# Holding GpSimd's low halves back until the first gated kernel is ready, with constants on the scalar queue, other image parts and more warm-up matmuls

## The chip, the cores and the metric

The kernel runs on one Trainium2 chip, as one program on all 8 cores. Each core takes 2 of the 16 samples; nothing passes between cores. The metric is the device time of one execution in microseconds (us), that of the slowest core.

## What is computed

```python
def block(x, ...):                              # x: 16 x 32 x 96 x 96, float32
    x = x + L0_conv(gn(x))                      # gn: each channel of each sample normalised on its own
    return x + L1_conv(gn(x))

def L0_conv(x):
    pooled = x.mean(axis=(-2, -1))
    gate = softmax(pooled @ gate_w.T + gate_b)  # 7 experts, one gate vector a sample
    kw1 = einsum('be,eoihw->boihw', gate, experts_w1) + conv1_w
    kb1 = gate @ experts_b1 + conv1_b           # kw2, kb2 in the same way
    out1 = relu(conv3x3(x, kw1) + kb1)          # every sample has its own kernels
    return x + conv3x3(out1, kw2) + kb2

def L1_conv(x):                                 # 2D Fourier modes -16..16, mixed over channels
    X = einsum('bcnm,in,jm->bcij', x, Px_f, Pt_f)
    out = einsum('bcij,coij->boij', X, R)
    return real(einsum('boij,in,jm->bonm', out, Px_i, Pt_i))
```

## The kernel before

A core works on its two samples s = 0 and 1 one behind the other. An image lies with 4 rows x 32 channels on the 128 partitions and 24 groups of 4 rows of 96 pixels along them (`xin`). Each engine runs an order that is written out by hand at the end of its block, and semaphores join them.

**Head.** SyncE issues the image of sample 0 in three parts (`load_x`, cut at the group numbers in `XP`), then the float constants (`cst`: identity, sums, ones, 200 KB), the small biases and gate weights (`sml`, 15 KB), the experts (`wx`, both convolutions), the image of sample 1, and the mode weights (`corn`) with the Fourier tables. VectorE's `prep_stats(0)` takes six batch statistics (L682, 4 groups each) as the parts land, waits for the constants and aggregates (L686). TensorE sums over partitions (`stats`), VectorE makes the scale and the gates (`prep_norm`, `gate_logits`, `gates`).

**High and low halves.** The convolutions run in float16 pairs. ScalarE writes the normalised image in float32 (`norm`) and its float16 high half (`g_b[:,0]`, L445), in four quarters of 6 groups for sample 0. GpSimd's `g_low(0, n)` (L354) subtracts to get the low half of quarter n. `g_a` holds a row-shifted copy: ScalarE's `copy_ga` (L451) writes half of the partitions for the quarters 0, 2 and 3, VectorE's (L711, L712) the rest.

**Gated kernels.** For convolution 1 of sample 0 VectorE blends the 8 experts itself with seven `blend_first(e)` (L770, one scalar_tensor_tensor each). The weights' scale needs their largest value over all partitions: `largest_weights`, `largest_bias`, a small TensorE matmul (L1294), `scales(0)` and `scales(1)`, a second small matmul (L1297, signals `wabs_all`), and `scales(2)`, which waits for it. Then `weights_high` (L788, L777, L779, L780; signals `kw1_done` 1) and `weights_low` (L793 and the same copies; `kw1_done` 2). For convolution 2 GpSimd blends: `gated_kernels(1, 0)` (L360, a product over all 8 experts) and `blend(1, 0)` (L366 to L368, three sums).

**Convolutions.** `conv1(k, s)` for k = 0 to 4 (5 groups each) takes 9 steps of two matmuls with 480 columns; the last 3 need the low weights. It waits for `ga_done`, the copies of the quarters it touches. In the middle of `conv1(3, 0)` stands `stats(1)`, which needs `prep_stats(1)` of VectorE. ScalarE's `relu` makes the outputs (it needs `biases`), GpSimd's `o_low` (L375) their low halves, VectorE's `copy_ob` (L801, L802) the shifted copy, and `conv2(0, 0)` needs `copy_ob` of k = 0 and 1 and the second kernel's weights. In the middle of `conv2(1, 0)` stands `logits(1)`, for which VectorE waits in `gate_logits(1)` (L716).

VectorE's order on sample 0, from the gates on: `blend_first` 0, 1, `scales` 0, `blend_first` 2, `scales` 1, `blend_first` 3, 4, `copy_ga(0,0)`, `blend_first` 5, `scales` 2, 3, `blend_first` 6, `weights_high`, `scales` 4, `weights_low`, `copy_ga(0,1)`, `scales` 5, 6, `biases`, `copy_ga(0,2)`, `copy_ga(0,3)`, `prep_stats(1)`, then the second kernel's `weights_high` and `weights_low`, and `copy_ob` 0, 1, 2.

`warm(n, ps)` (L1070) is n matmuls of 128x512 float16 into a bank that nobody reads.

Of the kernel before, what the change touches and what calls it, by code (L numbers as in the profile page):

```python
# [41 lines left out]
G = H // R  # L42
# [47 lines left out]
def conv_fourier_kernel(nc, x, corners, weights, small, consts, tables, x2_dram, out):  # L90
    with ExitStack() as ctx:
        def sb(name, shape, dtype=F32):
            return ctx.enter_context(nc.sbuf_tensor(name, shape, dtype))

        def sem(name):
            return ctx.enter_context(nc.semaphore(name))


        cst = sb("cst", [P, N32])
        tab = sb("tab", [P, N16], F16)  # L100
        sml = sb("sml", [P, 2 * EB + 2 * E])
# [73 lines left out]
        fw = bank[5:7]  # L175
# [26 lines left out]
        def const(name, rows=P):  # L202
            a, b = F32_CONSTS[name]
            return cst[0:rows, a:b]
# [16 lines left out]
        const_ld, tab_ld, weights_ld, zeroed = sem("const_ld"), sem("tab_ld"), [sem("weights_ld0"), sem("weights_ld1")], sem("zeroed")  # L221
# [13 lines left out]
        bias_done, kw1_done, kw2_done, r_done = sem("bias_done"), sem("kw1_done"), sem("kw2_done"), sem("r_done")  # L235
# [28 lines left out]
        OPARTS = [len(output_parts(k)) for k in range(NCH)]  # L264
        HG = G // 2
        XG = G // 3
        XP = (0, 8, 16, G)
        TG = G // TCH
        QG = G // 4
        QUARTERS = tuple((QG * n, QG * n + QG) for n in range(4))  # L270
# [17 lines left out]
        def store_out(eng, a, b):  # L288

            by_pool = sum(m < S * b for m in FINAL_POOL)  # L290
            eng.wait_ge(out_done, S * b - by_pool)
            if by_pool > 0:
                eng.wait_ge(out_pool, by_pool)
            at = slice(2 * W * a, 2 * W * b)
            eng.dma_start(out.rearrange("n s (q o) m -> n (s q) (o m)", q=2)[:, :, at],
                          results.rearrange("n s (q x) -> n (s q) x", q=2)[:, :, at]).then_inc(out_st, 16)
# [3 lines left out]
        @block.sync  # L300
        def _(sp):
            def load_x(s):
                for h in range(XCH):
                    sp.dma_start(xin[:, s, XP[h]:XP[h + 1]], x[s, :, XP[h]:XP[h + 1]]).then_inc(x_ld[s][h], 16)

            load_x(0)
            sp.dma_start(cst[:], consts).then_inc(const_ld, 16)
            sp.dma_start(sml[:], small).then_inc(const_ld, 16)
            for v in range(2):
                sp.dma_start(wx[:, v], weights[:, v]).then_inc(weights_ld[v], 16)  # L310
            load_x(1)
            for k in range(4):
                a, b = KR * k, KR * k + KR if k < 3 else K1
                for v in range(2):
                    sp.dma_start(corn[:, v, a:b], corners[v, :, a:b]).then_inc(corner_ld[k], 16)
                if k == 0:
                    sp.dma_start(tab[:], tables).then_inc(tab_ld, 16)

            for s in range(S):

                sp.wait_ge(x2_done, NCH * s + NCH - (NPOOL if s > 0 else 0))
                if s > 0:
                    sp.wait_ge(x2_pool, NPOOL)
                for r in range(R):
                    sp.dma_start(x2_dram[s, r::R].rearrange("g c m -> c g m"), xin[C * r:C * r + C, s]).then_inc(x2_st[s], 16)
            for s in range(S):
                sp.wait_ge(x2_st[s], 16 * R)
                sp.wait_ge(c2_ps, NCH * S)
                sp.dma_start(res[s].rearrange("n q o m -> n (q o m)"), x2_dram[s].rearrange("n c m -> n (c m)")).then_inc(res_ld[s], 16)
            for a, b in OUT:  # L330
                store_out(sp, a, b)
            sp.wait_ge(out_st, 16 * len(OUT))

        @block.gpsimd
        def _(pool):
# [9 lines left out]
            def step(ins):  # L345

                count["step"] += 1
                ins.then_inc(pool_step, 1)
                pool.wait_ge(pool_step, count["step"])

            def g_low(s, n):
                pool.wait_ge(gh_done, len(GN[0]) * s + n + 1)
                a, b = GN[s][n]
                nc.gpsimd.tensor_tensor(g_b[:, 1, a:b, 1:W + 1], norm[:, a:b], g_b[:, 0, a:b, 1:W + 1], ALU.subtract).then_inc(gl_pool, 1)  # L354

            def gated_kernels(v, s):

                pool.wait_ge(gate_done, s + 1)
                pool.wait_ge(weights_ld[v], 16)
                step(nc.gpsimd.tensor_tensor(gated, wx[:, v], gate[:, s].unsqueeze(2).to_broadcast([P, EB, DX * C]), ALU.mult))  # L360

            def blend(v, s):

                if s > 0:
                    pool.wait_ge((kw1_done, kw2_done)[v], 2 * s)
                step(nc.gpsimd.tensor_tensor(gated[:, 0:4], gated[:, 0:4], gated[:, 4:8], ALU.add))  # L366
                step(nc.gpsimd.tensor_tensor(gated[:, 0:2], gated[:, 0:2], gated[:, 2:4], ALU.add))
                nc.gpsimd.tensor_tensor(kwacc[:, v], gated[:, 0], gated[:, 1], ALU.add).then_inc(blended, 1)  # L368

                pool.wait_ge(blended, 2 * s + v)  # L370
# [22 lines left out]

            pool.wait_ge(zeroed, CLEARED)
            g_low(0, 0)
            g_low(0, 1)
            gated_kernels(1, 0)
            g_low(0, 2)
            g_low(0, 3)
            blend(1, 0)  # L400
            for k in range(NCH - 1):
                o_low(k, 0)
# [28 lines left out]
        def _(act):  # L431
# [135 lines left out]
            def final_copy(k):  # L567
# [3 lines left out]
                ps = zc_ps[S * k % 5][0:H, 0:4 * W]  # L571
                nc.scalar.mul(out_copies[:, n], ps, dsc[0:H, 3:4]).then_inc(out_copy, 1)  # L572

            act.wait_ge(zeroed, CLEARED)
            nc.scalar.activation(unread[:], stat[:, 0:1], ACT.Exp)
            normalise(0, 0)
# [73 lines left out]
        def _(dve):  # L650
# [26 lines left out]
            def prep_stats(s):  # L677
                flat = xin[:, s].rearrange("p g m -> p (g m)")
                for k in range(6):
                    if 4 * k in XP:  # L680
                        dve.wait_ge(x_ld[s][XP.index(4 * k)], 16)
                    ins = nc.vector.bn_stats(bst[:, k, :], flat[:, 384 * k:384 * k + 384])  # L682
# [381 lines left out]
        def _(pe):  # L1064
            PAIRS = ((0, 0), (0, 1), (1, 0))

            def warm(n, ps):

                for _ in range(n):
                    nc.tensor.matmul(ps[:], cst[:, 0:P // 2].bitcast(F16), cst[:, 0:256].bitcast(F16), start=True, stop=True)  # L1070
# [14 lines left out]
            def conv1(k, s, midway=None):  # L1085
                if k == 0:
                    pe.wait_ge(kw1_done, 2 * s + 1)
                a, b = groups(k)
                parts = sum(start < b for start, _ in GA[s])
                if s == 0:  # L1090
                    pe.wait_ge(ga_scalar, sum(n < parts for n in GA_SCALAR))
                pe.wait_ge(ga_done, len(GA[0]) * s + parts)
                if s > 0:
                    pe.wait_ge(x2_done, NCH * (s - 1) + k + 1)
                conv(k, s, (CG, b - a), cv[k], w1s, w1n, g_a, g_b, kw1_done, c1_ps, midway)
# [16 lines left out]
            def logits(s):  # L1112
                pe.wait_ge(gate_rhs, s + 1)
                nc.tensor.matmul(lg_ps, const("ones"), gwp[:], start=True, stop=True).then_inc(gate_sum, 1)
# [174 lines left out]
            pe.wait_ge(const_ld, 32)  # L1289
            stats(0)  # L1290
            logits(0)
            warm(3, fw[0])
            pe.wait_ge(wabs_rows, 1)
            nc.tensor.matmul(small_ps[0:3, P:2 * P], wabs[:], const("ident"), start=True, stop=True).then_inc(wabs_row, 1)  # L1294
            warm(2, fw[0])
            pe.wait_ge(wabs_one, 1)
            nc.tensor.matmul(small_ps[:, 2 * P:2 * P + 3], const("ones", 3), wone[:, 1:4], start=True, stop=True).then_inc(wabs_all, 1)  # L1297
            warm(6, fw[0])
            conv1(0, 0)
            conv1(1, 0)  # L1300
            conv1(2, 0)
# [164 lines left out]
```

## Time and profile before

| what | us |
|---|---|
| median of 2 runs (152.52 and 153.58) | 153.05 |
| the profiled execution | 153.2 |
| its span on the slowest core (core 4) | 151.3 |
| spans of the eight cores | 146.3 to 151.3 |

| engine, core 4 | busy us | share of the span |
|---|---|---|
| TensorE matmul (PE) | 100.8 | 67% |
| VectorE (DVE) | 116.6 | 77% |
| ScalarE (ACT) | 78.9 | 52% |
| GpSimd (POOL) | 48.2 | 32% |

The slices of the page show who is busy when, each digit a tenth of a slice of 3.8 us:

```profile
PE   0012645999189930797566999996098993699960
DVE  3358999999984999999999879996039679568670
ACT  3004992097513992079526799997046293132620
POOL 4000894036500899109337350550000000000540
PEclk9999999999956996599999999999559999689998
DMA  4999999999991000000591002978950000002485
```

VectorE has hardly a pause from 8 us to about 84 us. PEclk is the clock that TensorE was granted. A line of the timeline reads: start, duration, engine, line, operation, output<-inputs, shape, how many were merged, and in brackets how long the engine had been idle before it and what ended that.

### The profile page before, as it was taken

How to read it: one execution, taken by the hardware profiler on the slowest of the kernel's cores; microseconds unless marked ns; L12 is line 12 of the kernel's file. 1: busy time of each engine (PE TensorE's matmuls, PEld its weight loads, DVE VectorE, ACT ScalarE, POOL GpSimd, SP SyncE). 2: the span in 40 equal slices, each digit the busy share in tenths (PEclk: the TensorE clock that was granted, in tenths of full speed). 3: DMA queues.
4: the chain of work that ended last, by engine and by line, in shares of the span. 5: the costliest groups of instructions: out<-in, count | busy, mean ns of one | idle time of the engine just before them, and what ended most of it. 6: DMA issues, size and time to landing. Idle time of an engine off the chain costs nothing.

```text
span 151.3 us, 3421 instructions; the slowest of 8 cores (146.3 to 151.3 us)
## 1 busy us (share of the span) xinstructions
PE 100.8 (67%) x1366; PEld 70.0 (46%) x1366; DVE 116.6 (77%) x297; ACT 78.9 (52%) x129; POOL 48.2 (32%) x59
## 2 busy tenths in 40 slices
PE   0012645999189930797566999996098993699960
PEld 0011021456045520363333467996097881688850
DVE  3358999999984999999999879996039679568670
ACT  3004992097513992079526799997046293132620
POOL 4000894036500899109337350550000000000540
PEclk9999999999956996599999999999559999689998
DMA  4999999999991000000591002978950000002485
GB/s 126 177 312 272 345 323 326 338 313 331 340 331 43 0 0 0 0 4 2 97 186 33 4 0 55 188 115 224 245 121 0 9 4 0 0 4 65 147 246 173
DMA packets 11648, 20.81 MB, mean 138 GB/s; under 512 B 6832, under 2 KB 9264, under 8 KB 10416
## 3 DMA queue, kind: packets, MB, share of 16 engines
q1 hardware_dynamic: 11632, 20.59, 48.1%
q8 instruction: 11, 0.18, 0.5%
q14 instruction: 5, 0.04, 0.1%
HBM read 15.87 MB, written 4.72 MB: 136 GB/s over the span
## 4 chain that ended last, share of the span: by engine, by line
DVE 51%; PE 27%; issue 9%; DMA 5%; ACT 3%; POOL 1%; SPq 1%; DVEq 0%
PE bank L1081 6%; PE bank L1265 5%; DMA xin<-in_x 5%; DVE w2n L777 4%; PE bank L1130 4%; DVE g_a L712 4%; DVE kwacc L770 3%; PE bank L1146 3%; DVE bst L818 3%; DVE o_room L801 3%; DVE bst L682 3%; PE bank L1125 3%; DVE o_room L802 2%; DVE w1n L777 2%; DVE xin L809 2%
## 5 line engine op out<-in xcount | busy, mean ns | idle before, releaser
L1081 PE MATMUL bank<-g_a,w1s 128*64 128x480 f16 x90 | 23.0, 420 | 11.2 <-DVE xin L809 9.3
L1081 PE MATMUL bank<-o_room,w2n 128*64 128x480 f16 (+1 forms) x90 | 21.5, 394 | 4.8 <-DVE o_room L802 4.8
L1082 PE MATMUL bank<-g_b,w1n 128*64 128x480 f16 (+1 forms) x90 | 22.3, 412 | 0.0
L1082 PE MATMUL bank<-o_room,w2s 128*64 128x480 f16 (+1 forms) x90 | 21.5, 395 | 0.0
L1081 PEld LDWEIGHTS bank<-g_a,w1s 128*64 128x64 f16 x90 | 10.9, 124 | 20.7 <-DVE w1s L780 10.4
L375 POOL TENSOR_TENSOR o_room<-o_room 128x480 f16<-128x480 f32 (+3 forms) x16 | 12.4, 774 | 22.0 <-ACT o_room L473 21.3
L471 ACT ACTIVATE o_room<-bank,kb,wsc 128x480 f32<-128x480 f32 (+2 forms) x12 | 8.0, 680 | 17.9 <-PE bank L1082 17.9
L428 POOL TENSOR_TENSOR o_room<-t_hl,o_room 96x384 f32<-96x384 f32 x4 | 4.0, 996 | 40.6 <-ACT t_hl L572 40.5
L1081 PEld LDWEIGHTS bank<-o_room,w2n 128*64 128x64 f16 x90 | 10.1, 118 | 13.7 <-issue 8.0
L438 ACT ACTIVATE norm<-xin,nrm 128x576 f32<-128x576 f32 (+1 forms) x6 | 6.1, 1020 | 15.7 <-DVE nrm L694 15.7
L354 POOL TENSOR_TENSOR g_b<-norm,g_b 128x576 f16<-128x576 f32 (+1 forms) x5 | 7.4, 1479 | 14.0 <-ACT g_b L445 13.7
L1082 PEld LDWEIGHTS bank<-g_b,w1n 128*64 128x64 f16 x90 | 10.9, 125 | 1.0
L1265 PE MATMUL bank<-tab,norm 128*64 128x192 f16 x96 | 7.9, 288 | 3.7 <-issue 3.7
L1082 PEld LDWEIGHTS bank<-o_room,w2s 128*64 128x64 f16 x90 | 10.1, 118 | 0.0
L682 DVE BATCH_NORM_STATS2 bst<-xin 128x6 f32<-128x384 f32 x12 | 5.9, 548 | 4.9 <-DMA xin<-in_x 4.9
L473 ACT ACTIVATE o_room<-bank,kb,wsc 128x480 f16<-128x480 f32 (+3 forms) x16 | 9.5, 606 | 0.1
L925 DVE SCALAR_TENSOR_TENSOR g_a<-bank,g_b 128x384 f16<-128x384 f32 x8 | 4.5, 558 | 5.5 <-ACT g_b L565 5.5
L565 ACT ACTIVATE g_b<-bank 128x384 f16<-128x384 f32 x8 | 3.9, 491 | 9.0 <-PE bank L1265 9.0
L1212 PE MATMUL bank<-corn,u 128*32 128x128 f32 x272 | 8.2, 274 | 0.5 <-DVE u L866 0.5
L1130 PE MATMUL bank<-tab,g_b 128*128 128x192 f16 x64 | 8.5, 247 | 0.0
L526 ACT ACTIVATE u<-corn 128x640 f32<-128x640 f32 (+3 forms) x7 | 8.3, 1190 | 0.0
L844 DVE TENSOR_TENSOR t_hl<-bank,t_hl 96x512 f16<-96x512 f32 x12 | 7.7, 679 | 0.8 <-ACT t_hl L497 0.8
(156 smaller groups left out, 275.1 us busy)
## 6 DMA issues: line engine op xcount, KB each, us to landing
corn<-in_corners SPq DMA_DIRECT2D x6, 1088.0 KB, 22.0
corn<-in_corners SPq DMA_DIRECT2D x2, 1360.0 KB, 34.3
xin<-in_x SPq DMA_DIRECT2D x6, 384.0 KB, 9.0
x_scratch<-xin SPq DMA_DIRECT2D x8, 288.0 KB, 5.2
o_room<-x_scratch SPq DMA_DIRECT2D x2, 1152.0 KB, 11.5
out<-o_room SPq DMA_DIRECT2D x2, 576.0 KB, 4.1
out<-o_room SPq DMA_DIRECT2D x4, 288.0 KB, 3.6
wx<-in_weights SPq DMA_DIRECT2D x2, 384.0 KB, 8.3
```

What stands on the lines that cost most here:

```text
L375: nc.gpsimd.tensor_tensor(dst[p0:p1, 1, a:b, 1:W + 1], o32[p0:p1, k, g0:g0 + b - a], dst[p0:p1, 0, a:b, 1:W + 1], ALU.subtract).then_inc(o ...
L471: nc.scalar.activation(o32[0:p1, k, g0:g1], ps[0:p1, g0:g1], ACT.Relu, bias=kb[0:p1, s, 0:1], scale=ps_sc[0:p1, 0:1])
L473: ins = nc.scalar.activation(dst[p0:p1, 0, a:b, 1:W + 1], ps[p0:p1, g0:g0 + b - a], ACT.Relu, bias=kb[p0:p1, s, 0:1], scale=ps_sc[p0:p1, 0:1])
L526: nc.scalar.activation(u_room[:, room:room + b - a], corn_flat[:, a:b], ACT.Square, accum_out=square_sums[:, n:n + 1]).then_inc(squares_do ...
L682: ins = nc.vector.bn_stats(bst[:, k, :], flat[:, 384 * k:384 * k + 384])
L777: ins = nc.vector.tensor_copy(wn[C * q + C:C * q + 2 * C, t, :, C:M], wn[C * q:C * q + C, t, :, 0:C])
L844: nc.vector.tensor_tensor(t_v[1][:, :, cols], t_banks[s][k][0:W, :].rearrange("p (n c) -> p c n", c=C), t_v[0][:, :, cols], ALU.subtract). ...
L1081: nc.tensor.matmul(ps[0:64, 0:ng[0] * W], left[:, wp, d, :], lo[:, gp, a:a + ng[0], d:d + W], **edge)
L1082: ins = nc.tensor.matmul(ps[64:128, 0:ng[1] * W], right[:, wp, d, :], hi[:, gp, a:a + ng[1], d:d + W], **edge)
L1130: ins = nc.tensor.matmul(ps, lhs[a], rhs[b], start=(n == 0), stop=(n == len(PAIRS) - 1))
L1212: ins = nc.tensor.matmul(mix_ps[a][C * k:C * k + C, at:at + P], u[:, v, l, KR * k:KR * k + KR].rearrange("p k q -> p (k q)"), corn[:, v, K ...
L1265: ins = nc.tensor.matmul(zr_ps[k % 3][64 * l:64 * l + 64, S * H * o:S * H * (o + 1)], waves[:, pair].rearrange("p q l -> p (q l)"), rhs[:, l],
```

## The change

GpSimd waits for the first high half of kernel 1 (`kw1_done` 1) ahead of its second low half, and its product over the second convolution's experts comes after all four low halves. The constants are issued by ScalarE, ahead of its first wait, on its own queue. Both images come in parts of 12, 8 and 4 groups in place of 8, 8 and 8. The three warm-up matmuls behind `logits(0)` go, and there are 8 in place of 2 ahead of the second small matmul and 10 in place of 6 behind it.

```diff
-        XP = (0, 8, 16, G)
+        XP = (0, 12, 20, G)
@@ sync
             load_x(0)
-            sp.dma_start(cst[:], consts).then_inc(const_ld, 16)
-            sp.dma_start(sml[:], small).then_inc(const_ld, 16)
@@ gpsimd
             g_low(0, 0)
+            pool.wait_ge(kw1_done, 1)
             g_low(0, 1)
-            gated_kernels(1, 0)
             g_low(0, 2)
             g_low(0, 3)
+            gated_kernels(1, 0)
             blend(1, 0)
@@ scalar
+            act.dma_start(cst[:], consts).then_inc(const_ld, 16)
+            act.dma_start(sml[:], small).then_inc(const_ld, 16)
             act.wait_ge(zeroed, CLEARED)
@@ tensor
             stats(0)
             logits(0)
-            warm(3, fw[0])
             pe.wait_ge(wabs_rows, 1)
             nc.tensor.matmul(small_ps[0:3, P:2 * P], wabs[:], const("ident"), ...).then_inc(wabs_row, 1)
-            warm(2, fw[0])
+            warm(8, fw[0])
             pe.wait_ge(wabs_one, 1)
             nc.tensor.matmul(small_ps[:, 2 * P:2 * P + 3], const("ones", 3), wone[:, 1:4], ...).then_inc(wabs_all, 1)
-            warm(6, fw[0])
+            warm(10, fw[0])
             conv1(0, 0)
```

## Rows read from the trace of the kernel before

**Rows 1.** Page, part 4: shares of the chain that ended last, by engine.
```profile
DVE 51%; PE 27%; issue 9%; DMA 5%; ACT 3%; POOL 1%; SPq 1%; DVEq 0%
```
**Rows 2.** Cores: span and mean granted TensorE clock.
```profile
core 4: 151.3 us, clock 0.918
...
core 6: 146.3 us, clock 0.950
```
**Rows 3.** Timeline of VectorE, 0 to 11 us: image statistics.
```profile
9.23 1.02 DVE L682 BATCH_NORM_STATS2 bst<-xin 128x6 f32<-128x384 f32 x2 [1.03 <-DMA xin<-in_x]
10.29 0.32 DVE L686 BATCH_NORM_AGGREGATE stat<-bst 128x2 f32<-128x36 f32 x1
```
**Rows 4.** DMA issues: output<-input, count, KB each, median us to landing.
```profile
cst<-in_consts SPq DMA_DIRECT2D x1, 200.0 KB, 7.0
sml<-in_small SPq DMA_DIRECT2D x1, 15.0 KB, 7.5
```
**Rows 5.** Timeline of VectorE, 16.7 to 34 us: blending to the second image's statistics.
```profile
16.70 0.32 DVE L770 SCALAR_TENSOR_TENSOR kwacc<-wx,gate 128x96 f32<-128x96 f32 x1
17.06 1.34 DVE L770 SCALAR_TENSOR_TENSOR kwacc<-wx,gate,kwacc 128x96 f32<-128x96 f32 x1
...
24.17 0.15 DVE L752 TENSOR_SCALAR wsc<-bank 128x2 f32<-128x2 f32 x1
...
24.83 0.31 DVE L788 TENSOR_SCALAR w1n<-kwacc,wsc 128x96 f16<-128x96 f32 x1
...
26.24 0.22 DVE L757 TENSOR_SCALAR wsc<-bank,wsc 128x1 f32<-128x1 f32 x1
...
27.79 0.47 DVE L711 COPY g_a<-g_b 64x1152 f16<-64x1152 f16 x1
...
30.83 2.86 DVE L682 BATCH_NORM_STATS2 bst<-xin 128x6 f32<-128x384 f32 x6
```
**Rows 6.** Timeline of GpSimd, 17 to 36 us.
```profile
17.05 1.24 POOL L354 TENSOR_TENSOR g_b<-norm,g_b 128x576 f16<-128x576 f32 x1 [0.48 <-ACT g_b L445]
...
24.21 0.39 POOL L368 TENSOR_TENSOR kwacc<-u 128x96 f32<-128x96 f32 x1
32.66 2.92 POOL L375 TENSOR_TENSOR o_room<-o_room 32x96 f16<-32x96 f32 x4 [8.06 <-ACT o_room L473]
```
**Rows 7.** Timeline of TensorE: small matmuls, warm-up, first matmuls of both convolutions.
```profile
16.32 0.59 PE L1294 MATMUL bank<-cst,wabs 128*3 128x128 f32 x2 [0.22 <-DVE wabs L737]
...
21.12 0.58 PE L1297 MATMUL bank<-wone,cst 3*128 3x3 f32 x2 [3.24 <-DVE wone L748]
21.64 2.74 PE L1070 MATMUL bank<-cst 128*128 128x512 f16 x6
26.27 0.61 PE L1081 MATMUL bank<-g_a,w1s 128*64 128x480 f16 x1 [1.89 <-DVE w1s L780]
...
42.18 0.58 PE L1081 MATMUL bank<-o_room,w2n 128*64 128x480 f16 x1 [3.85 <-DVE o_room L802]
```
**Rows 8.** Windows, core 4: PE, PEld, DVE, ACT, POOL busy, granted clock, DMA.
```profile
44.00:48.00 4.00, 4.00 (x20) 1.95 (x16) 2.13 (x12) 1.35 (x1) 0.00 (x0) 0.51 0.37 150
```
**Rows 9.** Timeline of VectorE, 34 to 49 us: second kernel's weights, last copy, the wait for the logits.
```profile
34.37 0.30 DVE L788 TENSOR_SCALAR w2n<-kwacc,wsc 128x96 f16<-128x96 f32 x1
...
41.55 0.48 DVE L802 COPY o_room<-o_room 64x960 f16<-64x960 f16 x1
...
48.14 0.17 DVE L716 TENSOR_TENSOR lg<-bank,sml 128x7 f32<-128x7 f32 x1 [1.81 <-PE bank L1114]
```
**Rows 10.** Timeline of VectorE, 57 to 61 us: the same writing of weights, for sample 1.
```profile
57.54 0.31 DVE L788 TENSOR_SCALAR w1n<-kwacc,wsc 128x96 f16<-128x96 f32 x1
...
60.22 0.50 DVE L780 COPY w1s<-w1n 64x192 f16<-64x192 f16 x1
```
**Rows 11.** Timeline of GpSimd, 57 to 61 us: second kernel's blending, sample 1.
```profile
57.26 1.57 POOL L360 TENSOR_TENSOR u<-wx,gate 128x768 f32<-128x768 f32 x1
...
60.73 0.39 POOL L368 TENSOR_TENSOR kwacc<-u 128x96 f32<-128x96 f32 x1
```

## Prediction

> **What bounds the kernel now.** I read the page's chain first: VectorE holds 51% of the chain that ended last, TensorE 27% [rows 1]. I then read the cores: the slowest, core 4, spans 151.3 us, the fastest, core 6, 146.3 us, and the fastest has the higher mean granted clock, 0.950 against 0.918 [rows 2]. All times below are core 4's. The profiled execution took 153.2 us, 1.9 us more than its span, and lies 0.15 us above the median of 153.05 us, so a shift of the span is added to the median.
>
> Everything that the diff touches runs before 42.18 us, where the second convolution of sample 0 starts after 3.85 us of TensorE idleness that a VectorE copy ended [rows 7]. Until then VectorE sets the pace: it goes from blending to copies, to the second image's statistics and to the second kernel's weights without a pause of note, and its copy at 41.55 us, ending at 42.03, is what TensorE gets [rows 9]. So the question is only how much sooner or later VectorE comes to that copy. After it nothing of the order is changed, and I carry the shift to the end.
>
> Inside that stretch one thing stands out. The first blending instruction takes 0.32 us, the second, the same shape, 1.34 us [rows 5], and GpSimd begins its second low half at 17.05 us, just as the second one starts [rows 6]. GpSimd works back to back from 17.05 to 24.21+0.39 = 24.60 us, 7.55 us, and VectorE's float32 two-input operations and its copies wait for it, while the batch statistics and the reads of PSUM don't seem to.
>
> **The blending without GpSimd.** A free blending step costs 17.06-16.70 = 0.36 us [rows 5]. `blend_first` 0 to 5 is 2.16 us, `scales` 0 and 1 some 0.4 us (my estimate from the 0.15 and 0.22 us of like small operations in the same rows), `copy_ga(0,0)` 0.47 us by the first copy of the same kind [rows 5]. From 16.70 that gives 19.73 us, where before it was 24.17 us: 4.44 us are given back, all of it time lost to GpSimd between 17.06 and 24.17.
>
> **The warm-up takes 1.2 us of it.** `scales(2)` waits for `wabs_all`, and TensorE now has 8 warm-up matmuls ahead of the small matmul that signals it. They start when the first small matmul is through; that one begins at 16.32 us and takes 0.59 with its tail, and the warm-up behind it goes in at about 16.85. Six of them took 2.74 us with the 0.63 us tail of the last [rows 7], so (2.74-0.63)/5 = 0.42 us each; 8 end at 16.85+3.4 = 20.25, and the small matmul adds 0.6 [rows 7]: 20.85, with the signal 20.9 us. VectorE stands there from 19.73, so 1.2 us are lost. The lower level of the clock is assumed for all 8, as the rate of [rows 7] is that level; should it rise on the way, the loss is 0.8. The wait of 3.24 us that TensorE had ahead of this matmul [rows 7] shows the reverse order before: VectorE was the late one. Then `scales` 2, 3 and `blend_first(6)` take 24.83-24.17 = 0.66 us and `weights_high` 26.24-24.83 = 1.41 us [rows 5]: the first high half is ready at 22.97, against 26.24 before, 3.3 us sooner.
>
> **The same GpSimd work now falls on what follows.** GpSimd is released at 23.0 us with the same seven instructions (three low halves, the product, three sums), 7.55 us, to 30.55. Its old place was idle time from 24.60 to 32.66 us [rows 6], so GpSimd itself is not late for `o_low`. VectorE has 27.79-26.24 = 1.55 us for `scales(4)` and `weights_low` and 30.83-27.79 = 3.04 us for the three `copy_ga`, `scales` 5, 6 and `biases` until `prep_stats(1)` [rows 5], together 4.59 us, measured with GpSimd idle. How much of it goes through beside GpSimd is read at two places. Between 17.06 and 24.17 VectorE did 5 blends (1.80), the two scales (0.4) and the copy (0.47), 2.67 us of work in 7.11 us: 38% [rows 5, 6]. From 57.54 to 60.72 it did the very `weights_high` set, 1.41 us free, in 3.18 us beside the product and the sums of sample 1 (57.26 to 61.12): 44% [rows 10, 11]. At 44% it does 3.3 us of the 4.59 by 30.55, and 1.3 are left: `prep_stats(1)` begins at 31.85. At 38% it is 32.3. I take 31.9, as the work there is of the kind of [rows 10]. Before it was 30.83 [rows 5]: 1.1 us later. The ends: were nothing lost to GpSimd, 22.97+4.59 = 27.6, or 3.3 us earlier; were all work shut out, 30.55+4.59 = 35.1, or 4.3 us later.
>
> In one line for this stretch: the 4.44 us that GpSimd cost in blending are paid again, 31.9-27.6 = 4.3 us, among the copies, and the 1.2 us wait for the warm-up comes on top.
>
> By the Trainium skill (SBUF — State Buffer, section Who interferes with whom) GpSimd and VectorE share one port pair as an exclusive lock for a whole instruction, and copies, tensor_scalar and operations with two SBUF inputs are the kinds that need it, which is nearly everything behind `weights_high`. Taken to the letter it would give the upper end, 35.1 us; the rows let 38 to 44% through, as VectorE gets in between two GpSimd instructions.
>
> **Behind it.** `prep_stats(1)` is batch statistics and not touched, 2.9 us. `biases` ends about a microsecond late, at some 31 us, and `relu(0,0)` waits for it; it ran behind the convolution before, so GpSimd's `o_low` begins about 33.5 in place of 32.66 us [rows 6]. `weights_high(1,0)`, `weights_low(1,0)` and two `copy_ob` took 42.03-34.37 = 7.66 us beside it [rows 9]. They now begin at 35.5 or so, with `o_low` closer packed as its inputs wait ready: I add 0.5 us (from 0 up to 1.0, one blocked copy more). The blended second kernel, now ready at 30.55 in place of 24.60, is hidden: VectorE asks for it at 34.37 at the earliest [rows 9].
>
> **TensorE.** The 10 matmuls behind `wabs_all` start at 20.9 us; at 0.42 us each they end at 25.1, at half of that at 23.0, where the high half waits. `conv1(0,0)` starts at 23 to 25 in place of 26.27 [rows 7]. It needs the low weights two thirds through, which come at some 26.5 to 27 (27.79 before [rows 5]), and the later `conv1` wait for VectorE's copies to 31.9 and for `prep_stats(1)`. So its head start is worth nothing, and it is not late for anything either. The three matmuls taken away stood beside VectorE's work.
>
> **Constants and parts.** The last image part was waited for at 9.23 us, and two statistics of 0.51 us followed, then the aggregate at 10.29 without a wait [rows 3]. With 4 groups in the last part one statistic follows, at best -0.5. But the part of 12 groups lands later and brings three statistics at once, and the constants, which landed 7.0 and 7.5 us after their issue behind the image's three parts on one queue [rows 4], now go beside it on a second queue, so the image's last part is later by up to their share, some 0.5 us. I take -0.1, between -0.5 and +0.5.
> The Trainium skill (DMA: Bandwidth & Descriptors, section Issuing engines are not separate DMA queues) says that issuing from another engine saves only issue time, as all share the same 16 DMA engines; by it this term would be between 0 and +0.5. No row of before shows two queues at once.
>
> **Sum.** -4.4 (blending) +1.2 (warm-up) +4.3 (copies beside GpSimd) +0.5 (second weights) -0.1 (head) = +1.5 us: the second convolution starts at 43.7. 153.05+1.5 = 154.5 us.
>
> **Rivals.**
> - *Slower by 0.4 to 3 us, as summed*: 0.50, and 154.5 is its middle.
> - *No difference, 152.6 to 153.4*: the small operations behind `weights_high` slip through at some 60%, 4.5 us by 30.55, so the copies are done near 30.7. Both rows against it lie under 45%. 0.15.
> - *Faster by 0.5 to 3 us*: GpSimd waits for VectorE rather than the reverse, because VectorE has short operations in a row; the loss falls from 4.3 to about 2 us, `prep_stats(1)` begins at 29.6, and the end is at 152.2. It decides when `prep_stats(1)` begins before 30.3. For it speaks that the float16 copies are only 0.2 to 0.5 us long, against it [rows 10]. 0.20.
> - *TensorE keeps the full clock into the second convolution*: conv2 of k = 0 and 1 ran at the lower of the two levels (granted 0.51 of 2.4 GHz from 44 to 48 us [rows 8]), and VectorE then waited 1.81 us for the logits in its middle [rows 9]. At the upper level that wait goes: 154.5-1.8 = 152.7. Core 6, the fastest, has the higher mean clock. Against it: TensorE stays idle about 5 us before conv2, no less than the 3.85 before. 0.08.
> - *Slower by over 3 us*: nearly all copies are shut out, and `prep_stats(1)` begins at 34.5 or so, 3.7 us late; with +0.5 and -0.1 that is 157.1. 0.07.
>
> **How the numbers follow.** The range reaches from 151.5 to 156.6: it takes in the sum with its bounds, the no-difference and clock cases and most of the faster one. The forecast case alone is 153.5 to 156. 2%, about what a measurement of this kernel can tell from no change, is 3.1 us. Faster by more needs nearly all of the no-loss end: 0.06. Slower by more needs the last rival or the end of the first: 0.11. Within: 0.83.
>
> **What would show it.** The 7 `blend_first` at some 0.36 us each; VectorE idle some 1.2 us ahead of L752, ended by L1297; `kw1_done` 1 at 23 us; copies and small operations of over 0.8 us between 23 and 30.6; L682 of the second image at 31.9; conv2's first matmul at 43.7. I am wrong if L682 starts before 30.5, if the aggregate L686 moves by over 0.5 us, or if the clock of TensorE at conv2 is another.

## The result, and the profile after

The changed kernel takes 155.68 us (median of 12 runs, 154.56 to 156.94), the kernel before, measured beside it, 153.38 us (10 runs, 152.33 to 155.13). The ratio is 1.0141 with a 95% interval of 1.009 to 1.0193: slower by 1.4%, some 2.2 us, where +1.5 us was forecast. Some executions are longer, with a lower granted clock on the cores of one die (0 to 3 or 4 to 7): ratios leave them out, and where a profile below was such a one, its stage times on the two dies agree to 0.1 us. On its slowest core, now core 1, the profiled execution spans 152.8 us (148.2 to 152.8 over the cores). Its line numbers differ from those of before by one or two, and those of the experiments by up to three.

The chain that ended last, page, part 4, answers to [rows 1]:

```profile
DVE 52%; PE 27%; issue 9%; DMA 5%; ACT 3%; POOL 1%; DVEq 0%
```

The bound is the same engine with nearly the same share. The timeline of VectorE on core 1 has the head (compare [rows 3]):

```profile
8.19 2.86 DVE L683 BATCH_NORM_STATS2 bst<-xin 128x6 f32<-128x384 f32 x6 [5.87 <-DMA xin<-in_x]
11.09 0.32 DVE L687 BATCH_NORM_AGGREGATE stat<-bst 128x2 f32<-128x36 f32 x1
...
17.50 0.32 DVE L771 SCALAR_TENSOR_TENSOR kwacc<-wx,gate 128x96 f32<-128x96 f32 x1
17.85 0.32 DVE L771 SCALAR_TENSOR_TENSOR kwacc<-wx,gate,kwacc 128x96 f32<-128x96 f32 x1
...
19.83 0.32 DVE L771 SCALAR_TENSOR_TENSOR kwacc<-wx,gate,kwacc 128x96 f32<-128x96 f32 x1
21.85 0.16 DVE L753 TENSOR_SCALAR wsc<-bank 128x2 f32<-128x2 f32 x1 [1.71 <-PE bank L1297]
...
22.52 0.31 DVE L789 TENSOR_SCALAR w1n<-kwacc,wsc 128x96 f16<-128x96 f32 x1
22.87 0.58 DVE L778 COPY w1n<-w1n 32x96 f16<-32x96 f16 x3
...
24.07 1.26 DVE L794 SCALAR_TENSOR_TENSOR w1n<-kwacc,wsc,w1n 128x96 f16<-128x96 f32 x1
25.37 3.73 DVE L778 COPY w1n<-w1n 32x96 f16<-32x96 f16 x3
29.14 0.21 DVE L780 COPY w1s<-w1n 64x192 f16<-64x192 f16 x1
29.36 0.90 DVE L781 COPY w1s<-w1n 64x192 f16<-64x192 f16 x1
30.29 0.89 DVE L712 COPY g_a<-g_b 64x1152 f16<-64x1152 f16 x1
...
33.85 2.86 DVE L683 BATCH_NORM_STATS2 bst<-xin 128x6 f32<-128x384 f32 x6
```

Three things are to be read here. The six image statistics no longer come in pairs as the parts land. They run in one piece of 2.86 us, because the first part, of 12 groups, lands only at 8.19 us. That is so on three of the eight cores; over all eight the first statistic starts at 6.0 to 8.6 us, where it was 4.1 to 4.9. The blending steps take 0.32 us each, as they do without GpSimd, and VectorE then waits 1.71 us for the small matmul of L1297. And behind `weights_high` the same three copies that took 0.58 us at 22.87 take 3.73 us at 25.37.

GpSimd and TensorE of the same core, in their timelines, say why:

```profile
16.11 1.25 POOL L352 TENSOR_TENSOR g_b<-norm,g_b 128x576 f16<-128x576 f32 x1 [14.03 <-ACT g_b L444]
23.98 3.65 POOL L352 TENSOR_TENSOR g_b<-norm,g_b 128x576 f16<-128x576 f32 x3 [6.62 <-DVE w1s L781]
27.59 1.46 POOL L358 TENSOR_TENSOR u<-wx,gate 128x768 f32<-128x768 f32 x1
29.13 1.06 POOL L364 TENSOR_TENSOR u<-u 128x384 f32<-128x384 f32 x1
30.27 0.59 POOL L365 TENSOR_TENSOR u<-u 128x192 f32<-128x192 f32 x1
30.93 0.49 POOL L366 TENSOR_TENSOR kwacc<-u 128x96 f32<-128x96 f32 x1
```

```profile
17.11 0.59 PE L1294 MATMUL bank<-cst,wabs 128*3 128x128 f32 x2 [1.51 <-DVE wabs L738]
17.64 3.59 PE L1071 MATMUL bank<-cst 128*128 128x512 f16 x8
21.16 0.58 PE L1297 MATMUL bank<-wone,cst 3*128 3x3 f32 x2
21.68 3.02 PE L1071 MATMUL bank<-cst 128*128 128x512 f16 x10
```

GpSimd's seven instructions stand back to back from 23.98 to 31.42 us, 7.44 us, as they did from 17.05 to 24.60 before [rows 6]. The eight warm-up matmuls end at 21.2 us, and only then does the small one go, without any idle time ahead of it; before, TensorE had waited 3.24 us there [rows 7].

To compare whole executions and not two cores, I took the same instructions from the timelines of all eight cores. The table has the means, in us. From the second row on, they are counted from the first blending step, so that what happens in the head stays out of them:

| mean of eight cores | before | after | difference |
|---|---|---|---|
| first blending step, from the start | 16.47 | 17.12 | +0.65 |
| `scales(2)` | 7.46 | 4.27 | -3.19 |
| end of `weights_high(0,0)` | 9.50 | 6.31 | -3.19 |
| end of `weights_low(0,0)` | 11.05 | 12.70 | +1.65 |
| `prep_stats(1)` | 14.12 | 16.27 | +2.15 |
| first matmul of `conv2(0,0)` | 25.12 | 26.92 | +1.80 |
| `g_low_first` of sample 1 | 33.47 | 34.69 | +1.22 |

With the 0.65 us of the head conv2 starts 2.45 us later, and the low half of sample 1 1.87 us later. The slowest core's span is 1.5 us longer. So 0.6 us are won back between conv2's start and sample 1. There the granted clock differs; windows of core 1, first before, then after (columns as in [rows 8]):

```profile
41.00:45.00 4.00, 3.81 (x20) 2.09 (x22) 3.56 (x20) 1.08 (x1) 0.00 (x0) 0.50 0.83 299
```

```profile
44.00:48.00 4.00, 2.85 (x26) 1.71 (x26) 3.61 (x16) 0.27 (x1) 0.95 (x2) 1.00 0.36 141
```

On this core conv2 began at the lower level, 1.2 GHz, before, and at the upper one, 2.4 GHz, after. VectorE of the same core, which had waited 1.50 us for the logits of sample 1 before (1.81 us on core 4 [rows 9]), then doesn't wait for them:

```profile
49.19 0.17 DVE L717 TENSOR_TENSOR lg<-bank,sml 128x7 f32<-128x7 f32 x1
```

The other cores bear it out. In the first 4 us of conv2 five of the eight cores were granted 0.50 before, and none after. The mean wait for the logits fell from 1.10 to 0.25 us, and the stretch from conv2's start to `g_low_first` of sample 1 from 8.35 to 7.77 us, which is the 0.6. Over this kernel, the one before and the nine experiments, 88 cores in all, the stretch is 8.3 to 9.0 us on the 24 cores that were granted 0.50 there, and 7.2 to 8.0 us on all the others.

### The profile page after: what moved, and what is told of

Its sections match the earlier page's. It is cut to its first block, busy times and chain, and to the rows that moved or that the text cites. A ratio compares the mean times of both kernels' runs of the same rounds, so it can differ in the third digit from the quotient of the medians.

```text
span 152.8 us, 3435 instructions; the slowest of 8 cores (148.2 to 152.8 us)
## 1 busy us (share of the span) xinstructions
PE 101.4 (66%) x1373; PEld 71.8 (47%) x1373; DVE 116.3 (76%) x297; ACT 78.9 (52%) x129; POOL 48.1 (31%) x59
## 4 chain that ended last, share of the span: by engine, by line
DVE 52%; PE 27%; issue 9%; DMA 5%; ACT 3%; POOL 1%; DVEq 0%
PE bank L1266 5%; DMA xin<-in_x 5%; DVE w1n L778 5%; PE bank L1131 4%; DVE bst L683 4%; DVE g_a L713 4%; PE bank L1147 3%; PE bank L1126 3%; DVE bst L819 3%; DVE o_room L803 3%; DVE o_room L802 3%; PE bank L1082 3%; DVE w2n L778 2%; PE bank L1204 2%; PE bank L1071 2%
## 5 line engine op out<-in xcount | busy, mean ns | idle before, releaser
L1082 PE MATMUL bank<-o_room,w2n 128*64 128x480 f16 (+1 forms) x90 | 18.9, 360 | 5.0 <-DVE o_room L803 5.0
L1083 PE MATMUL bank<-o_room,w2s 128*64 128x480 f16 (+1 forms) x90 | 19.0, 360 | 0.0
L373 POOL TENSOR_TENSOR o_room<-o_room 128x480 f16<-128x480 f32 (+3 forms) x16 | 12.3, 770 | 17.4 <-ACT o_room L472 16.7
L470 ACT ACTIVATE o_room<-bank,kb,wsc 128x480 f32<-128x480 f32 (+2 forms) x12 | 8.0, 680 | 14.9 <-PE bank L1083 10.7
L1082 PEld LDWEIGHTS bank<-o_room,w2n 128*64 128x64 f16 x90 | 9.3, 109 | 12.4 <-issue 6.2
L867 DVE TENSOR_SCALAR u<-bank,cst 128x306 f32<-128x306 f32 x8 | 5.3, 763 | 6.4 <-PE bank L1204 6.4
L1107 PE MATMUL bank<-slots,cst 128*128 128x12 f32 x4 | 1.0, 317 | 12.7 <-DVE slots L675 12.7
L1083 PEld LDWEIGHTS bank<-o_room,w2s 128*64 128x64 f16 x90 | 9.3, 109 | 0.0
L1131 PE MATMUL bank<-tab,g_b 128*128 128x192 f16 x64 | 9.1, 257 | 0.0
```

Source lines behind the costliest of these rows:

```text
L373: nc.gpsimd.tensor_tensor(dst[p0:p1, 1, a:b, 1:W + 1], o32[p0:p1, k, g0:g0 + b - a], dst[p0:p1, 0, a:b, 1:W + 1], ALU.subtract).then_inc(o ...
L470: nc.scalar.activation(o32[0:p1, k, g0:g1], ps[0:p1, g0:g1], ACT.Relu, bias=kb[0:p1, s, 0:1], scale=ps_sc[0:p1, 0:1])
L1082: nc.tensor.matmul(ps[0:64, 0:ng[0] * W], left[:, wp, d, :], lo[:, gp, a:a + ng[0], d:d + W], **edge)
L1083: ins = nc.tensor.matmul(ps[64:128, 0:ng[1] * W], right[:, wp, d, :], hi[:, gp, a:a + ng[1], d:d + W], **edge)
L1131: ins = nc.tensor.matmul(ps, lhs[a], rhs[b], start=(n == 0), stop=(n == len(PAIRS) - 1))
```

## The experiments

Every edit is to the changed kernel, unless it says otherwise. The stage times are means over eight cores, as in the table above.

**GpSimd's order back.**

```diff
             g_low(0, 0)
-            pool.wait_ge(kw1_done, 1)
             g_low(0, 1)
+            gated_kernels(1, 0)
             g_low(0, 2)
             g_low(0, 3)
-            gated_kernels(1, 0)
             blend(1, 0)
```

> The changed kernel with GpSimd's order of before (no wait on the first weights, the product between the second and third low half); constants, parts and warm-up stay changed. Times are means over the eight cores; before and the changed kernel have prep_stats(1) at 30.6 and 33.4 us and the first matmul of conv2 at 41.6 and 44.0. Theory (GpSimd's seven instructions cost VectorE as much behind weights_high as they did in blending, and more per microsecond, as VectorE's operations there are short): counted from the first blend, prep_stats(1) comes at 14.1 to 14.6 us as before, not at 16.3; conv2 starts near 42.3; the whole is 1.5 to 2 us faster than the changed kernel, 153.7 to 154.2 us. The wait at scales(2) is 0. Rival (the head alone, 0.7 us late through the constants' queue and the parts, is the loss, and holding GpSimd back is neutral): prep_stats(1) stays at 16.3 us from the first blend and the time at 155.5.

Measured: `prep_stats(1)` 14.12 us and conv2 24.98 us behind the first blend, `scales(2)` at 7.47. The theory's stage times hold, the rival's 16.3 does not. The time is 154.87 us, ratio 1.0085 (0.995 to 1.0221), above the expected 153.7 to 154.2 and with an interval that includes both the kernel before and the changed one. So the gain in the whole time isn't shown, and the stage times carry this one: the hold-back, beside the longer warm-up, costs 26.92-24.98 = 1.9 us up to conv2.

**The warm-up of before.**

```diff
             logits(0)
+            warm(3, fw[0])
...
-            warm(8, fw[0])
+            warm(2, fw[0])
...
-            warm(10, fw[0])
+            warm(6, fw[0])
```

> The changed kernel with the warm-up matmuls of before (3, 2 and 6 in place of 0, 8 and 10). Theory (the eight matmuls ahead of the small one hold wabs_all back and VectorE waits 1.7 us for it): VectorE's idle time ahead of scales(2) falls below 0.2 us and the first high half is ready 1.3 to 1.7 us sooner from the first blend. GpSimd is released as much sooner, so prep_stats(1) comes 1.2 to 1.7 us sooner too, 14.6 to 15.1 us behind the first blend in place of 16.3. conv1 starts at the lower clock, which costs nothing while it waits for copies. Time 154.0 to 154.7. Rival (the warm-up pays at conv2, which ran at the upper clock from its start on the slowest core of the changed kernel, 0.205 us between matmuls in place of 0.40): conv2's two first groups are slow again and give back 0.6 to 1.8 us, time 155.2 to 156.

Measured: `scales(2)` at 2.57 us behind the first blend in place of 4.27, `prep_stats(1)` at 14.56 (just sooner than the 14.6 to 15.1 expected), conv2 at 25.13. Time 153.23 us, ratio 0.9992 (0.9954 to 1.003), which lies wholly under the changed kernel's interval. The timeline of VectorE, core 4, has no idle time ahead of L753, and the copies behind it wait as in the changed kernel:

```profile
19.63 0.32 DVE L771 SCALAR_TENSOR_TENSOR kwacc<-wx,gate,kwacc 128x96 f32<-128x96 f32 x1
19.86 0.15 DVE L753 TENSOR_SCALAR wsc<-bank 128x2 f32<-128x2 f32 x1
...
23.37 3.74 DVE L778 COPY w1n<-w1n 32x96 f16<-32x96 f16 x3
```

The rival, that the longer warm-up pays at conv2, falls: with the short warm-up five of the eight cores are granted the full clock in the first 4 us of conv2, as many as in the changed kernel, and the stretch from there to sample 1 takes 7.9 us against 7.8. The time is under the theory's range, 153.2 where 154.0 to 154.7 stood, and why is open. The profiled execution had its aggregate 0.3 us sooner than the changed kernel's, at 10.39 us, but one execution doesn't speak for the median.

The two together make a square. The three kernels other than before also have the new parts and the constants on ScalarE's queue; both act ahead of the first blend, and so the time is counted from there to conv2, us:

| | warm-up 3, 2, 6 | warm-up 0, 8, 10 |
|---|---|---|
| GpSimd's order of before | 25.12 (before) | 24.98 (first experiment) |
| GpSimd held back | 25.13 (this one) | 26.92 (the change) |

Neither costs anything alone. With GpSimd in its old place VectorE is so slow in blending that the eight matmuls are through in time; held back, it is through 1.7 us ahead of them. The hold-back alone is worth nothing up to conv2: 25.12 against 25.13. Behind it, it has one effect that the forecast didn't count. TensorE's idle time ahead of conv2 (means over the cores) is 2.8 to 3.2 us in the six kernels with GpSimd held back as in the change, and 3.3 to 3.8 us in the three with its order of before. With the short warm-up `g_low_first` of sample 1 then comes 33.1 and 33.2 us behind the first blend (this kernel and the one with the constants on SyncE's queue as well), against 33.5, 33.1 and 33.8 with the order of before. That is 0.3 us or so, from one execution each, and no ratio shows it.

**The constants back on SyncE's queue.**

```diff
             load_x(0)
+            sp.dma_start(cst[:], consts).then_inc(const_ld, 16)
+            sp.dma_start(sml[:], small).then_inc(const_ld, 16)
...
-            act.dma_start(cst[:], consts).then_inc(const_ld, 16)
-            act.dma_start(sml[:], small).then_inc(const_ld, 16)
             act.wait_ge(zeroed, CLEARED)
```

> The changed kernel with the constants issued by SyncE behind the first image again. The aggregate of the first image's statistics is at 10.05 us before and 10.71 in the changed kernel (means of the cores). Theory A (constants on a second queue take their share of the 16 DMA engines from the image): the parts land 0.3 to 0.8 us sooner and the aggregate comes at 10.0 to 10.4. Theory B (the 12-group part is the cause, it lands as late as 7.3 us and leaves six statistics in a row to do): the aggregate stays at 10.6 to 10.8. The rest follows one for one: time 155.1 by A, 155.6 by B.

**The parts back to 8, 8 and 8 groups.**

```diff
-        XP = (0, 12, 20, G)
+        XP = (0, 8, 16, G)
```

> The changed kernel with image parts of 8, 8 and 8 groups again, constants still on ScalarE's queue. Theory B (the parts are the cause of the late head): the first statistics start near 5 us in place of 7.3, and the aggregate comes at 9.7 to 10.2, the image being in by 9.2, in place of 10.71. Theory A (the second queue is the cause): statistics start sooner but the last part lands near 9.9, and the aggregate stays at 10.7 to 11. Time 155.0 by B, 155.7 by A.

Measured, the aggregate of the first image's statistics, us:

| | parts 8, 8, 8 | parts 12, 8, 4 |
|---|---|---|
| constants behind the image, SyncE | 10.05 (before) | 9.55 (constants back) |
| constants on ScalarE's queue | 10.77 (parts back) | 10.71 (the change) |

Each cell is one execution. The queue costs 0.7 to 1.2 us here, as theory A has it; the parts are worth 0.5 us, but only with the constants behind the image. Theory B, that the parts are the cause, missed both times: the aggregate moved with the constants and not with the parts. Of theory A's two values one was passed, 9.55 for an expected 10.0 to 10.4, and one held, 10.77 for 10.7 to 11. The other experiments repeat the right-hand column. With parts of 12, 8 and 4 groups the aggregate came at 10.71, 10.64, 10.39 and 10.76 us in the four kernels with the constants on ScalarE's queue, and at 9.55, 9.83, 9.71, 9.68 and 9.47 in the five with them on SyncE's, 1.0 us sooner in the mean. The times go the same way, though the intervals are wide: constants back 154.41 us, ratio 0.9979 (0.9909 to 1.0049), which is under the 155.1 expected; parts back 154.84 us, ratio 1.016 (1.0098 to 1.0222). DMA issues with the constants on ScalarE's queue (the change, core 1), and then on SyncE's (constants back, core 4); x2 stands for the same part of both images:

```profile
xin<-in_x SPq DMA_DIRECT2D x2, 576.0 KB, 9.3
xin<-in_x SPq DMA_DIRECT2D x2, 384.0 KB, 10.0
...
xin<-in_x SPq DMA_DIRECT2D x2, 192.0 KB, 9.6
cst<-in_consts ACTq DMA_DIRECT2D x1, 200.0 KB, 7.1
sml<-in_small ACTq DMA_DIRECT2D x1, 15.0 KB, 8.3
```

```profile
xin<-in_x SPq DMA_DIRECT2D x2, 576.0 KB, 7.9
xin<-in_x SPq DMA_DIRECT2D x2, 384.0 KB, 8.6
...
xin<-in_x SPq DMA_DIRECT2D x2, 192.0 KB, 8.8
cst<-in_consts SPq DMA_DIRECT2D x1, 200.0 KB, 6.6
sml<-in_small SPq DMA_DIRECT2D x1, 15.0 KB, 7.2
```

Over all eight cores each image part takes 1.4 us longer to land beside the second queue, and the constants themselves, issued 1.4 us sooner, take 0.3 (`cst`) and 1.2 us (`sml`) longer from issue to landing. In the kernel before they had never been what VectorE waited for by more than 0.7 us. With the constants back and the new parts they are what it waits for on all eight cores, by 0.3 to 1.7 us, and its aggregate is the sooner all the same. The Trainium skill (DMA: Bandwidth & Descriptors, section Issuing engines are not separate DMA queues) says that DMAs issued by different engines run on the same 16 DMA engines and interleave. The later landings here agree with that, and they have a price: 215 KB of constants put 1.16 us onto the image with parts of 12, 8 and 4 groups, and 0.72 us with equal ones.

**The parts alone.** To the kernel before:

```diff
-        XP = (0, 8, 16, G)
+        XP = (0, 12, 20, G)
```

> The kernel before with image parts of 12, 8 and 4 groups as the only change. Theory (the parts help as long as the constants stay behind the image on one queue; with the constants back, the changed kernel's aggregate came at 9.55 us against 10.05 before): the aggregate at 9.4 to 9.8 us as a mean of the cores, everything behind it as before (conv2 25.1 us behind the first blend), time 0.3 to 0.6 us under before, ratio 0.996 to 0.998. Rival (9.55 was the luck of one execution): 10.0 to 10.2 and a ratio of 1.000.

Measured: the aggregate at 9.83 us, just over the range, 0.2 under before; conv2 25.24 us behind the first blend. Time 153.43 us, ratio 0.9984 (0.9934 to 1.0033). The sign is as expected, but the interval includes 1, so a gain in time isn't shown. The aggregates of the five executions with these parts and the constants on SyncE's queue, 9.47 to 9.83 us, are each under the 10.05 of before, by 0.4 us in the mean.

**Product and sums beside the statistics.** To the kernel before, with parts 12, 8, 4:

```diff
             g_low(0, 0)
             g_low(0, 1)
-            gated_kernels(1, 0)
             g_low(0, 2)
             g_low(0, 3)
+            pool.wait_ge(ga_done, 4)
+            gated_kernels(1, 0)
             blend(1, 0)
```

> The kernel before with parts of 12, 8 and 4 groups, and with GpSimd's product and three sums held back until VectorE's last copy of the first image (ga_done 4), so that they run beside prep_stats(1), whose batch statistics were never seen to wait. The low halves keep their place. Theory (what VectorE loses to GpSimd depends on what VectorE has to do meanwhile: copies and two-input operations wait, statistics don't): the 3.6 us of product and sums leave the blending, prep_stats(1) comes 12.0 to 12.7 us behind the first blend in place of 14.1, the six statistics still take 2.9 us. GpSimd's low halves of the outputs start up to 1 us late and fall more on the second weights. conv2 24.0 to 24.6 us behind the first blend in place of 25.1; time 0.8 to 1.6 us under before. Rival (the loss is conserved, wherever the work is put, as it was in the changed kernel): conv2 at 25.1 to 25.5 and a ratio of 0.997 to 1.0.

Measured: `prep_stats(1)` 11.82 us behind the first blend (14.12 before), conv2 24.05 (25.12). Time 152.25 us, ratio 0.9916 (0.9865 to 0.9967): faster than both kernels. Against its own partner, the kernel with the parts alone, the times don't decide, as the intervals overlap (0.9934 to 1.0033 there); the stage times do, 24.05 against 25.24 us for conv2. Core 7, timelines of VectorE and then of GpSimd:

```profile
27.23 2.86 DVE L683 BATCH_NORM_STATS2 bst<-xin 128x6 f32<-128x384 f32 x6
30.13 0.32 DVE L687 BATCH_NORM_AGGREGATE stat<-bst 128x2 f32<-128x36 f32 x1
30.48 0.17 DVE L675 TENSOR_TENSOR slots<-cst,stat 128x12 f32<-128x12 f32 x1
31.00 0.31 DVE L789 TENSOR_SCALAR w2n<-kwacc,wsc 128x96 f16<-128x96 f32 x1 [0.35 <-POOL kwacc L368]
```

```profile
27.28 1.47 POOL L360 TENSOR_TENSOR u<-wx,gate 128x768 f32<-128x768 f32 x1 [6.20 <-DVE g_a L713]
28.83 1.00 POOL L366 TENSOR_TENSOR u<-u 128x384 f32<-128x384 f32 x1
```

The six statistics take 2.86 us with GpSimd at work beside all of them, exactly as they do without it [rows 5]. Of the 2.3 us won up to here 1.2 are given back until conv2. By the timelines that is because `o_low`, which has to come behind the sums, now runs on for 6.8 us in one piece beside the second weights and the copies; no run tests it by itself. The rival, a loss that is conserved wherever the work goes, falls: it is conserved among operations that wait.

**Held back, with a short warm-up and the constants on SyncE's queue.**

```diff
-            warm(8, fw[0])
+            warm(3, fw[0])
```

and the constants as above.

> The changed kernel with the constants back on SyncE's queue and 3 warm-up matmuls in place of 8 ahead of the second small one (10 behind it stay). Theory (the hold-back alone is neutral, 25.1 us from first blend to conv2, and 8 matmuls ahead of the small one cost 1.8 us, while 3 end before VectorE asks): VectorE doesn't wait at scales(2), which comes 2.6 us behind the first blend; conv2 25.0 to 25.3 us behind it, not 26.9; the aggregate at 9.5 to 9.8. Time 152.4 to 152.9, ratio 0.996 to 0.999. Rival (what costs 1.8 us is TensorE's clock or the 10 matmuls behind the small one): conv2 stays at 26.3 or more.

Measured: `scales(2)` 2.57 us behind the first blend, `prep_stats(1)` 14.57, conv2 25.25, the aggregate at 9.68 us. Time 152.99 us, ratio 0.9974 (0.9923 to 1.0025). With these two mended, the change is level with the kernel before. The 10 matmuls behind the small one are still in it and cost nothing up to conv2 (25.25 us, and 25.24 with the parts alone).

**What blocks: GpSimd's low halves as zeros.** It leaves out the low halves of the quarters 1 to 3 of the first image.

```diff
             def g_low(s, n):
                 pool.wait_ge(gh_done, len(GN[0]) * s + n + 1)
                 a, b = GN[s][n]
+                if (s, n) in ((0, 1), (0, 2), (0, 3)):
+                    nc.gpsimd.memset(g_b[:, 1, a:b, 1:W + 1], 0.0).then_inc(gl_pool, 1)
+                    return
```

> The changed kernel with GpSimd writing zeros to the low halves of quarters 1 to 3 of the first image in place of subtracting; it leaves out these low halves, and everything waits as in the changed kernel. It asks what VectorE waits for. Theory (VectorE's two-input operations and copies wait for a GpSimd instruction that reads SBUF or takes the port): the float32 subtract of L794 of 1.26 us, beside the first low half, falls to 0.3 to 0.5 if it is GpSimd's reading that blocks, the three copies behind it, 3.7 us in the changed kernel, to under 2. Rival (any GpSimd instruction blocks for its duration): L794 and the copies take as long as the memsets last, one blocked operation for each of them. Counted from the first blend, prep_stats(1) at 13.0 to 14.5 us by the theory, where it is 16.3 in the changed kernel.

Measured, core 1, VectorE and then GpSimd:

```profile
23.14 0.31 DVE L797 SCALAR_TENSOR_TENSOR w1n<-kwacc,wsc,w1n 128x96 f16<-128x96 f32 x1
23.48 2.68 DVE L781 COPY w1n<-w1n 32x96 f16<-32x96 f16 x3
```

```profile
23.03 1.65 POOL L353 MEMSET g_b<- 128x576 f16 x3 [6.61 <-DVE w1s L784]
24.64 1.46 POOL L361 TENSOR_TENSOR u<-wx,gate 128x768 f32<-128x768 f32 x1
```

The two-input operation beside a memset takes 0.31 us in place of 1.26: it waits for GpSimd's reading, not for its writing. The copies take 2.68 us, past my "under 2": they end at 26.16, just behind the product's 26.10, so how much of it the memsets cost, and how much the product, this run doesn't separate. `prep_stats(1)` comes at 13.99 us, within the range; GpSimd's row of instructions is 2.0 us shorter and VectorE 2.3 us sooner. Time 153.74 us, ratio 1.007 (1.002 to 1.012), whose interval overlaps that of the changed kernel.

**Both: low halves held back and the sums late.** To the kernel of two experiments ago:

```diff
             g_low(0, 3)
+            pool.wait_ge(ga_done, 4)
             gated_kernels(1, 0)
```

> The kernel of e7 (low halves held back, constants on SyncE's queue, warm-up 3 and 10) with the product and sums held until VectorE's last copy of the first image as in e6. Between e6 and this one only the place of three low halves differs, 3.7 us of GpSimd: beside blending in e6, beside the low weights and copies here. Theory (the loss goes with how long GpSimd is busy beside operations that wait, a little more beside short ones): VectorE loses 2.1 us up to prep_stats(1) in e6 (11.8 us behind the first blend, 9.7 free) and 2.2 to 2.8 here, so prep_stats(1) at 11.9 to 12.5 and conv2 at 24.0 to 24.4 us behind the first blend; time as e6, ratio 0.990 to 0.995. Rival (short copies get in between GpSimd's instructions, as the hold-back needs if it is to gain): prep_stats(1) at 11.4 or sooner.

Measured: `prep_stats(1)` 12.12 us and conv2 24.32 us behind the first blend, as the theory has it and against the rival. Time 152.11 us; the ratio of 0.983 has an interval of 0.9728 to 0.9933 that overlaps that of the kernel with the sums alone, and its stage times are 0.3 us behind that one's, so it isn't shown to be the better of the two. It has 4 runs only. The free work in that expectation, 9.7 us, is 0.5 us too much: with nothing lost it is 4.60 us to the end of `weights_high` and 4.62 from there, 9.2 in all. The sums-late kernel before it so lost 2.6 us and this one 2.9, where 2.1 and 2.2 to 2.8 were reckoned; the comparison of the two stands.

## Why the prediction was right, and where its terms were off

The forecast, +1.5 us by contention that moves with GpSimd and a warm-up that becomes a wait, has the right sign and the right mechanism, and the time, +2.2 us, lies in its range. That the sum came so close is partly luck: four of its steps were off by 0.6 to 1.0 us each, and the errors cancelled in good part. In the table, the means over eight cores again.

| term, us | forecast | measured |
|---|---|---|
| blending and warm-up, to the end of `weights_high` | -3.2 | -3.19 |
| copies beside GpSimd, from there to `prep_stats(1)` | +4.3 | +5.3 |
| second weights, from there to conv2 | +0.5 | -0.35 |
| head, to the first blend | -0.1 | +0.65 |
| sum, at conv2 | +1.5 | +2.45 |
| from conv2 to sample 1 | 0 | -0.6 |

- **Blending** (-4.4): VectorE arrives at `scales(2)` 2.57 us behind the first blend when it waits for nothing (the old warm-up), and not 3.0, as `scales` 0 and 1 overlap with their neighbours. Without the wait the gain would have been 7.46-2.57 = 4.9 us.
- **Warm-up** (+1.2): 1.7 us, for the same reason; the small matmul itself came as worked out, 0.42 us for each of the eight. The two errors are one, and so the two terms together, 3.2 us, are exact. The square of experiments shows the wait to be what the warm-up cost.
- **Copies beside GpSimd** (+4.3): this term was the one most under-sized. From the end of `weights_high` to `prep_stats(1)` VectorE took 14.12-9.50 = 4.62 us before, with GpSimd idle, and 16.27-6.31 = 9.96 us in the changed kernel; with the old warm-up it is 14.56-4.60 = 9.96 too. The loss is 5.3 us. GpSimd's last sum ended 13.85 us behind the first blend, 2.4 us ahead of `prep_stats(1)`; so 2.2 us of work had got through in 7.5 us, 29% and not the 44% of [rows 10]. It is less than the 7.5 us of the upper end, at which all work is shut out. The 38% read from the blending was too high as well. With the 2.57 us above it is 31%, 2.2 us of work in 7.11.
- **Second weights** (+0.5): the stretch from `prep_stats(1)` to conv2 fell from 11.00 to 10.65, so this term had the wrong sign, and it hid most of the error of the one above. The closer packing of `o_low` that I feared did not come. It began 1.4 us behind the start of the second image's statistics in place of 1.7, so a little more of it fell beside them, where VectorE doesn't wait; whether that is the whole reason isn't shown.
- **Head** (-0.1): +0.65 us, and by its own sign of being wrong, an aggregate that moves by over 0.5 us, this step missed. I took the constants' share of the image at 0.5 us and set the shorter last part against it. The share is 1.16 us, or 1.0 in the mean of the repeats, and the gain of the parts, 0.5 us, is lost beside it, since the first part of 12 groups then lands late. The sharing that the Trainium skill states (DMA: Bandwidth & Descriptors, section Issuing engines are not separate DMA queues) pointed the right way; the upper end of my bounds, +0.5, was too low.
- **TensorE**: I carried conv2's shift to the end unchanged. The rival of a full clock at conv2, to which I gave 0.08, came true in part on top of the forecast, by the mechanism that it names: the wait for the logits went from 1.10 to 0.25 us, and 0.6 us were won. Against it I had reckoned with 5 us of idle time ahead of conv2. It was 2.8 us, the mean of the cores, where it was 3.7 before, as `conv1` ended late with VectorE's copies. That TensorE's clock at conv2 is another was also among the prediction's signs of being wrong. No run sets this clock by itself; that it goes with the stretch behind conv2 is read from 88 cores.

The rival in which short copies get in between GpSimd's instructions is refuted by three kernels: 14.56, 14.57 and 12.12 us are each 0.3 to 0.5 us worse than their partners with GpSimd beside blending (14.12 twice, 11.82). The rival of no difference describes the change without its warm-up and its constants' queue.

## What to carry to other kernels

Work of GpSimd that VectorE waits for is not made cheaper by moving it from one row of two-input operations and copies to another; put it beside operations that don't wait, here the batch statistics, and they lose nothing by it. Then look at what GpSimd does next, for that moves too: 1.2 of the 2.3 us won here were lost again that way. Whoever speeds up one engine has to look at what another put ahead of the next handshake: filler that had ended in time is in the way once its partner is early. A second DMA queue does not bring small constants for nothing; it takes its bytes out of the transfer that everything waits for. And a sum of terms has to be held against the stages one by one: this one came out well while one of its two large terms was 1 us short.

## What the runs showed of the hardware

- A GpSimd memset does not hold up a VectorE operation with two SBUF inputs (0.31 us beside it), a GpSimd tensor_tensor does (1.26 us). The Trainium skill (SBUF — State Buffer, section Who interferes with whom) says so, and this trace agrees.
- Over a row of instructions the wait is not a full exclusion. Beside 7.4 to 7.6 us of GpSimd work VectorE lost 4.9 us among blending steps and 5.3 us among short copies; some 30% of its work went on.
- Six batch statistics (128x384 float32) took 2.86 us with and without GpSimd at work beside them.
- Three copies of 32x96 float16 took 0.58 us alone and 3.73 us beside GpSimd, over six times as long.
